# A batch's residual sums and expert input made one batch later, with a buffer of its own for the normalised feed-forward

## The edit

- The base of batches 0 and 1 is made in the body of the following batch, on GpSimd between the power `fr` and the power `rssm`; that of batch 2 in its own body before the squares. The loops of GpSimd, SyncE and VectorE over batches become straight code.
- The expert input `xf` of batches 0 and 1 is made on VectorE in the following batch's body, between `ffn_stats` and the sum `gsum`.
- `ffn_norm` writes to a new buffer `shn`, on which the base is then made, and waits until the previous base is stored from it. ScalarE's `copy_down` waits for `fn_ready` of the batch before and no longer for the store. `h1` is written after the previous batch's base is made.
- SyncE asks for the decay rows of batch b + 2 after storing `xf` of batch b.

```diff
--- before.py
+++ after.py
@@ -144,6 +144,7 @@
         xhT = sb("xhT", [P, 2 * KD * SEQ])
         xnT, hT = carve(xhT, (KD, SEQ), (KD, SEQ))
         sh = sb("sh", [P, HALF, D])
+        shn = sb("shn", [P, HALF, D])
         h1 = sb("h1", [P, HALF, D])
         xf = sb("xf", [P, HALF, D])
         stats = sb("stats", [P, TILES, 6])
@@ -355,20 +356,20 @@
 
             def store_base(b):
                 sp.wait_ge(s["base_ready"], b + 1)
-                sp.dma_start(out[bass.ds(b * SEQ, SEQ), :].rearrange("(a p) d -> p a d", p=P), sh[:])\
+                sp.dma_start(out[bass.ds(b * SEQ, SEQ), :].rearrange("(a p) d -> p a d", p=P), shn[:])\
                     .then_inc(s["base_stored"], 16)
 
-            def body(b, last):
-                at = bass.ds(b * SEQ, SEQ)
-                if not last:
-                    spread(b + 1, False)
+            spread(1, False)
+            for b in range(BATCH):
                 sp.wait_ge(s["xf_ready"], HALF * (b + 1))
-                sp.dma_start(xf_s[at, :].rearrange("(a p) d -> p a d", p=P), xf[:]).then_inc(s["xf_stored"], 16)
-                if last:
+                sp.dma_start(xf_s[b * SEQ:(b + 1) * SEQ, :].rearrange("(a p) d -> p a d", p=P), xf[:])\
+                    .then_inc(s["xf_stored"], 16)
+                if b + 2 < BATCH:
+                    spread(b + 2, False)
+                if b == LASTB:
                     sp.wait_ge(s["hid_ps"], KF)
                     load_w1(2)
                 store_base(b)
-            batches(sp, body)
 
             sp.wait_ge(s["eoT_ps"], KD)
             load_w2(2)
@@ -485,19 +486,18 @@
                 chain.link(gp.tensor_tensor(h1[:], h1[:], beta.unsqueeze(1).to_broadcast(by_half), ALU.add))
                 chain.link(gp.tensor_tensor(h1[:], h1[:], x[:, bass.ds(b * HALF, HALF), :], ALU.add))
 
+            def scaled_ffn(chain, b):
+
+                gp.wait_ge(s["fn_ready"], HALF * (b + 1))
+                chain.mark(gp.tensor_tensor(shn[:], shn[:], gamma.unsqueeze(1).to_broadcast(by_half), ALU.mult))
+
             def base(chain, b):
 
-                gp.wait_ge(s["fn_ready"], HALF * (b + 1))
-                chain.link(gp.tensor_tensor(sh[:], sh[:], gamma.unsqueeze(1).to_broadcast(by_half), ALU.mult))
-                gp.tensor_tensor(sh[:], sh[:], h1[:], ALU.add).then_inc(s["base_ready"], 1)
-
-            BASE = 3
-            FIRST = chain.n
-            PER = 1 + BASE + FIRST - 3
-
-            def body(b, last):
-                chain = Count(gp, s["pool"], FIRST + b * PER, wait_alone)
-                i = b + 1
+                chain.settle()
+                gp.tensor_tensor(shn[:], shn[:], h1[:], ALU.add).then_inc(s["base_ready"], 1)
+
+            for b in range(BATCH):
+                i, last = b + 1, b == LASTB
                 if not last:
                     dt_mid(chain, i)
                     dt_out(chain, i)
@@ -508,6 +508,10 @@
                     gp.tensor_tensor(g[:, at, :], g[:, at, :], zs[n], ALU.mult).then_inc(s["g_ready"], 1)
                 if not last:
                     norm_pow(b + 1, fr[:], fve[:], s["fve_ready"], s["fr_ready"])
+                if 0 < b < LASTB:
+                    residuals(chain, b - 1)
+                    scaled_ffn(chain, b - 1)
+                    base(chain, b - 1)
                 norm_pow(b + 1, rssm[:], ssq[:], s["ssq_ready"], s["rssm_ready"])
                 if not last:
                     square(i, 0)
@@ -515,17 +519,14 @@
                 wait_alone(gp, s["ssq2_ready"], HALF * (b + 1))
                 chain.link(gp.tensor_scalar(ssq2[:], ssq2[:], 1.0 / D, EPS_RMS, ALU.mult, ALU.add))
                 gp.tensor_tensor(rmoe[:], ssq2[:], mhalf[:, 0, 0:HALF], ALU.pow).then_inc(s["rmoe_ready"], 1)
+                if b == LASTB - 1:
+                    scaled_ffn(chain, b)
+                    residuals(chain, b)
+                    base(chain, b)
                 if not last:
                     for q in range(1, PAIRS):
                         square(i, q)
-                    residuals(chain, b)
-                    base(chain, b)
-                    assert chain.n == PER, chain.n
-            batches(gp, body)
-
-
-            done = FIRST + LASTB * PER + 1
-            chain = Count(gp, s["pool"], done, wait_alone)
+
             residuals(chain, LASTB)
 
             gp.wait_ge(s["xf_stored"], 16 * (BATCH + 1))
@@ -574,8 +575,9 @@
                     .then_inc(s["wtab_ready"], 1)
 
             norm_pow(BATCH, fr[:], fve[:], s["fve_ready"], s["fr_ready"])
+            scaled_ffn(chain, LASTB)
             base(chain, LASTB)
-            done += BASE
+            done = chain.n
 
             gp.wait_ge(s["base_stored"], 16 * (BATCH + 1))
             for t in range(NE):
@@ -722,7 +724,7 @@
                         w1_round(0, c)
                     for c in range(2):
                         w2_round(0, c)
-                act.wait_ge(s["base_stored"], 16 * (b + 1))
+                act.wait_ge(s["fn_ready"], HALF * b)
                 copy_down(b, 0)
                 if not last:
                     decays_out(i)
@@ -1279,8 +1281,9 @@
 
             def ffn_norm(b):
                 ve.wait_ge(s["fr_ready"], b + 1)
-                for half in range(HALF):
-                    ve.tensor_scalar(sh[:, half, :], sh[:, half, :], fmv[:, half, 0:1], fr[:, half:half + 1],
+                ve.wait_ge(s["base_stored"], 16 * (b + 1))
+                for half in range(HALF):
+                    ve.tensor_scalar(shn[:, half, :], sh[:, half, :], fmv[:, half, 0:1], fr[:, half:half + 1],
                                      ALU.subtract, ALU.mult).then_inc(s["fn_ready"], 1)
 
             def w1_rest(t, par, k):
@@ -1425,6 +1428,8 @@
                 if not last:
                     ffn_sum(b, 1)
                     ffn_stats(chain, b)
+                if 0 < b < LASTB:
+                    moe_input(b - 1)
                 ve.wait_ge(s["gsq_ready"], 2 * (b + 1))
                 ve.tensor_reduce(gsum[:], gsq.rearrange("p c t -> p t c"), AX.X, ALU.add).then_inc(s["gsum_ready"], 1)
                 if last:
@@ -1454,6 +1459,7 @@
                 ve.wait_ge(s["rssm_ready"], b + 1)
                 ve.wait_ge(s["xres_ready"], b + 1)
                 ve.wait_ge(s["o_ps"], b + 1)
+                ve.wait_ge(s["base_ready"], b)
                 for half in range(HALF):
                     ve.scalar_tensor_tensor(h1[:, half, :], (pO_last if last else pO)[half], rssm[:, half:half + 1],
                                             xres[:, half, :], ALU.mult, ALU.add).then_inc(s["h1_ready"], 1)
@@ -1466,8 +1472,9 @@
                     ve.wait_ge(s["h1T_ps"], b + 1)
                     ve.tensor_copy(h1T.rearrange("p k t -> p (k t)"), tB[:, :]).then_inc(s["h1T_ready"], 1)
                     moe_input(b)
-                else:
+                elif b == LASTB - 1:
                     moe_input(b)
+                ve.wait_ge(s["rmoe_ready"], b + 1)
                 ve.wait_ge(s["lg_ps"], b + 1)
                 ve.tensor_tensor(lg[:, bass.ds(b * HALF, HALF), :],
                                  tA[:, 0:HALF * NE].rearrange("p (a e) -> p a e", a=HALF),
@@ -1478,7 +1485,7 @@
                 else:
                     assert chain.n == PER, chain.n
             LASTN = 1 + 2 * EARLY + 1 + 1 + 4 + 2
-            with ve.Fori(0, LASTB - 1) as b:
+            for b in range(LASTB - 1):
                 body(b, False, True)
             body(LASTB - 1, False, False)
             body(LASTB, True, False)
```

## What the kernel has to compute

```python
xn = layernorm(x)
# Mamba block, mixture of experts
h = rmsnorm(xn) -> mamba2 (in_proj, conv, scan over the sequence, gated rmsnorm, out_proj) + xn
xf = rmsnorm(h, norm_moe_w)                 # the "expert input"
logits = xf @ gate_w.T                      # top 2 of 8, softmax of the two
eo = silu(xf @ w1[e].T) @ w2[e].T           # per expert
attn = h + sum of eo * weight
# feed-forward
s = relu(xn @ up) ** 2 @ down + (xn @ expert_weight) * (sum of the top 2 of xn @ gate_w)
ffn = (s - mean(s)) * rsqrt(var(s) + 1e-5) * gamma + beta
out = x + attn + ffn
```

## Where the time went without the edit

| | us |
|---|---|
| median of three runs | 348.74 (347.27 to 348.97) |
| the profiled execution's own time | 351.87 |
| its span in the trace | 350.1 |
| TensorE busy | 304.9 (87%) |
| VectorE busy | 256.0 (73%) |
| ScalarE busy | 150.2 (43%) |
| GpSimd busy | 152.9 (44%) |

### One profiled run, no edit

The page is one execution under the profiler, slowest core; times in us unless marked ns, Lnnn a source line. Parts: engine busy times, 40 slices in busy tenths (PEclk is TensorE's granted clock), DMA queues, the critical chain, the costliest instruction groups (busy, mean ns, idle before and its releaser), DMA issues.

```text
span 350.1 us, 5200 instructions
## 1 busy us (share of the span) xinstructions
PE 304.9 (87%) x1758; PEld 257.6 (74%) x1758; DVE 256.0 (73%) x603; ACT 150.2 (43%) x283; POOL 152.9 (44%) x181
## 2 busy tenths in 40 slices
PE   1999999978999799999389656959999999999990
PEld 1788678755688656788246445959999999999980
DVE  3278955799657985375978885996987988879830
ACT  1753516532265303348201821525655646556400
POOL 5436240481404801406610546333973748555253
PEclk9999999999999957999789666989999999999996
DMA  7949403000020000030000011314676647673032
GB/s 218 365 154 386 204 3 122 0 30 30 0 121 0 30 31 0 6 115 30 30 2 0 31 30 39 128 56 138 173 225 204 157 153 190 199 226 37 0 38 34
DMA packets 14038, 34.44 MB, mean 98 GB/s; under 512 B 1665, under 2 KB 9665, under 8 KB 11969
## 3 DMA queue, kind: packets, MB, share of 16 engines
q1 hardware_dynamic: 10176, 29.41, 23.7%
q0 software_dynamic: 3712, 4.72, 8.3%
q10 hardware_dynamic: 128, 0.03, 0.1%
HBM read 28.89 MB, written 5.28 MB: 98 GB/s over the span
## 4 chain that ended last, share of the span: by engine, by line
PE 63%; DVE 18%; issue 7%; POOL 3%; DMA 2%; ACT 2%; DVEq 0%; POOLq 0%
PE bank L823 26%; PE bank L1103 13%; PE bank L925 8%; PE bank L986 6%; DVE dense L1380 3%; PE bank L987 2%; PE bank L941 2%; PE bank L1080 2%; POOL out L553 2%; DVE dense L1379 2%; DVE hs_lo_all L1526 1%; DMA out<-eo,slot 1%; PE bank L1133 1%; DVE hs_hi_all L1524 1%; DVE w_lo L1295 1%
## 5 line engine op out<-in xcount | busy, mean ns | idle before, releaser
L553 POOL DMA_INDIRECT out<-eo,slot x24 | 36.6, 1527 | 45.2 <-DVE eo L1530 36.8
L925 PE MATMUL bank<-keep 128*128 128x256 f32 x128 | 43.3, 459 | 0.0
L823 PE MATMUL bank<-xT_hi,w_hi 128*128 128x288 f32 x128 | 39.4, 308 | 1.0 <-DVE xT_lo L1518 1.0
L777 ACT ACTIVATE hs_all<-bank 128x288 f32<-128x288 f32 x64 | 26.3, 411 | 32.3 <-PE bank L823 32.3
L823 PE MATMUL bank<-xT_hi,w_lo 128*128 128x288 f32 x128 | 38.6, 302 | 0.0
L823 PE MATMUL bank<-xT_lo,w_hi 128*128 128x288 f32 x128 | 38.2, 299 | 0.0
L1103 PE MATMUL bank<-hs_hi_all,w_hi 128*128 128x288 f32 x112 | 35.4, 316 | 0.0
L543 POOL DMA_INDIRECT xg<-xf_s,slot x24 | 28.4, 1182 | 15.5 <-issue 6.6
L823 PE MATMUL bank<-xhT,dense 128*128 128x256 f32 x144 | 34.9, 402 | 0.0
L986 PE MATMUL bank<-dense 128*64 128x256 f32 x64 | 23.5, 452 | 12.6 <-DVE dense L1386 12.6
L1103 PE MATMUL bank<-hs_lo_all,w_hi 128*128 128x288 f32 x112 | 33.7, 301 | 0.0
(11 more groups left out here) (224 smaller groups left out, 678.6 us busy)
## 6 DMA issues: line engine op xcount, KB each, us to landing
wraw<-in_w SPq DMA_DIRECT2D x16, 1024.0 KB, 5.7
dense<-da_s SPq DMA_DIRECT2D x8, 512.0 KB, 4.4
dense<-in_in_projT SPq DMA_DIRECT2D x1, 1160.0 KB, 7.5
keep<-in_up SPq DMA_DIRECT2D x1, 1024.0 KB, 9.6
keep<-in_down SPq DMA_DIRECT2D x1, 1024.0 KB, 12.1
xf_s<-xf SPq DMA_DIRECT2D x4, 256.0 KB, 2.2
out<-sh SPq DMA_DIRECT2D x4, 256.0 KB, 2.2
x<-in_x SPq DMA_DIRECT2D x2, 256.0 KB, 6.3
```

The costliest lines, as they stand in the source:

```text
L553: gp.indirect_dma_start(out, bass.IndirectOffsetOnAxis(ap=rows_of(t, c), axis=0), eo[0:SUBS[c], t % 2, c, :], None, compute_op=ALU.add)\
L777: act.activation(hs[:, f, 0:n], pH[f % 3][:, 0:n], ACT.Silu).then_inc(s["hs_ready"], 1)
L823: ins = pe.matmul(out_, l, r, start=(n == 0), stop=(n == len(pairs) - 1))
L925: ins = pe.matmul(pW[half][:, 0:D], tok(u, f, half), wdn[:, f, :], start=(f == 0), stop=(f == KU - 1))
```

## On the chip

Change in run time: -3.4%.

The changed kernel takes 335.97 us, median of four runs (335.52 to 338.09); the kernel before takes 348.86 us, median of the runs beside it. That is 12.9 us faster. The ratio of the times is 0.9657, 95% interval 0.9596 to 0.9719. Now and then a run of a kernel is slow by over 1.5% against its fastest (here one of the kernel before, 354.62 us); medians are over all runs, ratios and intervals leave the slow ones out. The profiled execution took 338.09 us with a span of 336.3 us (350.1 us before).

What follows compares the result with a forecast made beforehand. TensorE was taken to set the dense part's pace, except where batches begin and it waits for VectorE. Gaps of 3.0 and 2.9 us, half clock 6.2 and batch 3 0.5: 12.6 off 348.74 gives 336.2 us, range 332 to 343.

Steps and rivals of the forecast that it cites:

- The sum: Whole kernel: both gaps, the half clock behind the second and batch 3 give 12.6 us off 348.74 us, so 336.2 us.
- The scans wait for GpSimd: Start of batches 1 and 2: a VectorE scan takes 1.68 us instead of 0.68 us while GpSimd makes the base.
- Both gaps go: Before the first heads of batches 1 and 2: TensorE's idle times of 2.96 and 2.88 us vanish.
- 3.0 us from the first gap, 9.1 us from the second with its half clock: TensorE at batches 1 and 2: gaps give 3.0 and 2.9 us, full clock after the second gives 6.2 us.
- The expert input leaves VectorE's chain: Start of batches 1 and 2: the expert input moves into GpSimd's hole too; no size of its own.
- Batch 3 keeps its contention, 0.5 us: Batch 3: most contention stays, since base and squares of batch 2 only swap places; gain 0.5 us.
- The hole in which GpSimd waits has a microsecond or so of room: GpSimd's 11.29 us wait: sum of squares and feed-forward norm each have about a microsecond of room, so nothing is taken off.

## Looking back

### Why the prediction was right, and where a step of it was not

**The main cause.** The gain comes from taking the four GpSimd operations of the base (a batch's residual sums) away from the start of the next batch, where they hold up VectorE's scans and so the first of TensorE's eight heads. With the base and the expert input `xf` of batches 0 and 1 back in their old places, but the base made on only 16 of 256 columns and the rest left out, the kernel took 337.21 us; with both there at full width 348.76 us; with the base alone moved by one batch 337.43 us. So 11.6 us hang on the length of those operations (the first two were measured on different chips, where the kernel before took 350.37 and 350.17 us). The kernel as changed took 335.97 us, 0.9657 of the time before.

**The sum.** Predicted were 12.6 us off and 336.2 us; measured were 12.9 us off and 335.97 us. That the two are so close is in part luck, as the term for the gaps shows below.

**"The scans wait for GpSimd": right.** A scan of 256 columns beside the base took 1.68 us and takes 0.67 us now; one of 128 columns went from 1.43 to 0.40 us. With base and expert input put back, the slow scans and one small sum before batch 1's first head were 3.9 us longer than beside the narrow base; less the 0.6 us that the head has to spare, that is the gap of 3.21 us. The Trainium skill, page "SBUF — State Buffer", section "Who interferes with whom", says that a VectorE instruction with two SBUF inputs contends with a GpSimd instruction that reads SBUF, over ports that are locked exclusively. The traces agree: the scan reads `dense` and `eye`, both in SBUF, and it ended 0.55 us after the GpSimd operation beside it (77.52 against 76.97 us in that kernel), nearly its own 0.67 us. The same section says that a `tensor_reduce` never contends on this chip; the sum `gsum` took 1.97 us beside two of the base's operations and 1.93 us without them, which agrees.

**"Both gaps go": right.** TensorE's idle times before the first heads of batches 1 and 2 were 2.96 and 2.88 us and are none; by the starts of the heads 3.56 and 3.29 us were gained there.

**"3.0 us from the first gap, 9.1 us from the second with its half clock": the wrong step.** It read one execution's clock as if it were the kernel's. With only batch 1's base and expert input moved, so that the gap before batch 1 stayed (3.21 us), the kernel took 344.29 us (342.18 to 344.93); with only batch 0's moved, so that the gap before batch 2 stayed (3.18 us), 343.56 us (341.27 to 345.43). Against 337.43 us with the base moved for both batches, the first gap is worth 6.9 us and the second 6.1 us in medians, 4.8 to 7.5 and 3.8 to 8.0 us over the single runs: both about twice the idle time, with no difference between them that these runs can tell. The traces show what is added: half clock, which can follow either gap. With the first gap alone TensorE ran at 1.2 GHz from about 79.2 to 82.6 us, while in the kernel before it kept 2.4 GHz after the same gap and then ran at 1.2 GHz for about 13.4 us after the second. In the two executions that were read, the prediction's split does hold: 3.6 us at the first gap, 3.3 us and 6.0 us of half clock at the second. So the term was true of that trace and not of the kernel, and the sum came out because the mis-sized terms lean opposite ways: 6.9 + 6.1 = 13.0 us against 3.0 + 9.1 = 12.1 us. That was luck. In the working itself, 13.4 us at the granted clocks of its own rows is 6.9 us at full clock, not 7.2, which would give 6.5 us back in place of 6.2; and 348.74 less 12.6 is 336.1.

**"The expert input leaves VectorE's chain": true, and worth nothing.** With the expert input alone moved the kernel took 350.05 us, ratio 0.9992 to the kernel before (0.9946 to 1.0039), and both gaps stayed at 3.2 us. With the base alone moved it took 337.43 us, ratio 0.9648 against the whole change's 0.9657. In its old place, once the base is moved, the expert input fills time in which VectorE would wait for TensorE's logits: it takes 0.87 us and 0.62 us of such waiting is left behind it. Being in the chain of waits was no proof of worth, as the next wait stood ready behind it. The prediction gave it no term of its own.

**"Batch 3 keeps its contention, 0.5 us": the size close, the time taken back by the clock.** Its gap went from 5.44 to 4.74 us of idle time, 0.7 us less, and the scans there are still slow (1.43 and 1.46 us). What ends the gap is now GpSimd's last square, and no longer the first head. The half clock around it took about 1 us back, since more of it falls on work. With batches 0 and 1 put back and only batch 2's order changed, the gap was 4.74 us too, and the time was that of the kernel before within the noise (ratio 0.995, 0.9889 to 1.0012).

**"The hole in which GpSimd waits has a microsecond or so of room": too cautious.** The base's four operations took 5.3 us there, not 6, and left 5.45 us of it. The base's store was issued at 98.72 us and the norm that needs its buffer began at 103.98 us.

### What to carry to other kernels

When VectorE's instruction is much longer than its twins of the same shape, look at what GpSimd runs in that instant, and move the GpSimd work to where VectorE waits or runs what it doesn't disturb (here a sum that took 1.97 us beside it and 1.93 us without). Price an idle gap of TensorE at more than its length: here 3.2 us of idle time cost 6 to 7 us in medians. Take the clock's part from several executions, since one trace may show none of it after one gap and all of it after another.

### What the runs showed of the hardware that was not expected

- How long the half clock lasts behind a gap of about 3 us differs from execution to execution. After the gap before batch 1 it was absent in two traces (kernel before, and the one with base and expert input of batches 0 and 1 put back: granted clock 1.00 from 79.36 to 84.00 us) and about 3.4 us long in two others (the kernel with this gap alone, and the one with only the expert input moved). After the gap before batch 2 it came in all four traces that have this gap: 13 to 14 us in the kernel before and with only the expert input moved, about 10 us with this gap alone and with both put back:

```profile
79.36:84.00 4.64, 4.64 (x25) 3.24 (x26) 4.64 (x11) 0.00 (x0) 0.00 (x0) 1.00 0.00 0
122.89:133.00 10.11, 10.11 (x29) 6.45 (x30) 6.17 (x17) 1.72 (x3) 1.32 (x6) 0.52 0.00 0
```

  The Trainium skill, page "TensorE: Matmul & The Clock Gate", section "What's actually happening", says that the hardware's look at activity runs freely and does not start with the kernel, so that the number of slow products at a kernel's start differs from run to run. The traces agree that the clock differs between executions, here behind gaps in the middle; no run here shows what it is tied to.
- The spread between runs goes with the clock. Runs of the kernel before took 346.62 us at a mean clock of 0.943 and 350.38 us at 0.929; 19 of them on one chip ran from 345.66 to 355.07 us. The kernels without the two gaps stayed within 0.8 us (base moved alone, 336.95 to 337.71 us), 1.6 us (narrow base, 335.85 to 337.45 us) and 2.6 us (the whole change, 335.52 to 338.09 us).
- The contention costs both sides: GpSimd's `h + x` took 1.73 us beside scans, with both put back, and 1.27 us in the hole.
